# Adding the experts' output straight into the result, and a first stage that transposes raw rows

## The chip, the core and the metric

One core of a Trainium2 chip runs the whole program. The metric is the device time of one execution in microseconds, as the median of several runs; lower is better. PE is the matrix engine, DVE the vector engine, ACT the scalar engine, POOL GpSimd, SP the engine that mostly issues DMAs. A matmul reads a stationary and a moving operand from SBUF and writes to a PSUM bank.

## What is computed

A graph attention layer over 6250 nodes and 100000 edges (sorted by target) and a mixture of 8 experts, each with a residual; cut to what matters:

```python
def gnn(x, src, dst, W_src, W_dst, att_src, att_dst, ...):     # x: layer-normed, 6250 x 256
    h_src = (x @ W_src).reshape(n, 4, 64)
    a_src = einsum('nhc,hc->nh', h_src, att_src)
    a_dst = einsum('nhc,hc->nh', (x @ W_dst).reshape(n, 4, 64), att_dst)
    e = leaky_relu(a_src[src] + a_dst[dst], 0.2)
    p = exp(e - segment_max(e, dst)[dst])
    out = segment_sum(p / segment_sum(p, dst)[dst] * h_src[src], dst) + bias
    return prelu(layernorm(out) * ln_gamma + ln_beta)
def ffn(x, Wg, W1, b1, W2, b2, ...):                           # x: layer-normed
    values, index = top_k(x @ Wg + bg + bias, 2)
    combine = one_hot(index) * softmax(values)
    return sum_over_experts(combine * (relu(x @ W1 + b1) @ W2 + b2))
x = x + gnn(layernorm(x)); x = x + ffn(layernorm(x))
```

## The kernel before

The nodes are 49 tiles of 128 rows. The program has four blocks; between two of them all engines meet.

**First stage** (lines 210 to 475). SP loads x in 7 chunks of 7 tiles, two in flight. DVE takes the mean and variance of every tile, then one inverse root for all 49 (`inverse_root`, a bit trick and three Newton steps of small operations). Only then ACT normalises a tile into `xn` (L311), PE transposes it (L458), ACT rounds the result to `xTh` (L325), DVE takes the rest `xTl` (L425), PE multiplies both with the weights' high and low parts (L473, 264 columns: 256 of h and 8 attention sums), and DVE copies the bank to `hs` (L420) and `a_tab` (L421). SP stores each chunk to `h_src_table` (L285). At the end DVE and POOL find the largest attention sum over all nodes (`partition_all_reduce`, L353) and DVE makes the node tables.

**Wide check** (lines 478 to 556). A block in which every engine reads `is_wide`; only where the attention sums spread by more than 40 does it work out exact maxima. Here it does nothing.

**Edge loop** (lines 562 to 891). The edges are 98 steps of 1024. POOL gathers 8 x 128 rows per step out of `h_src_table` with indirect DMAs (L655) into one of 6 slots; DVE builds selection matrices and weights the rows, PE sums them by target. A step may gather once `msg_used` says that its slot is free.

**Experts** (lines 897 to 1586). The tiles are 7 groups of 7. For each group the lists of `AT` give the step number `n` at which each part of its preparation is issued: on DVE scale, bias, statistics, root, gamma, beta, negative and positive part; on POOL a DMA that adds x (L1081, groups 2 to 6); then on DVE second statistics and root, on PE transposes and the gate's logits (`columns`, `gate`), on DVE the choice of two experts, the places and the block table (L1356 to L1400), and on POOL 14 scatters of rows to `x_sorted` by expert (L1089). From step BLK0 = 31 on, step n also runs block b = n - BLK0 of 128 sorted rows: SP loads its rows five blocks ahead (`load_block`, L1040; the first of a group waits for all scatters of that group, L1033), PE transposes them and runs two layers (L1529 to L1531, L1553 to L1555), ACT scales the result into one of four `yb` (L1180), and POOL adds it by indirect DMA to `acc_dram` (L1100). There are 105 blocks: 7, 14, 14, 14, 14, 14 and 28 for groups 0 to 6. Every engine works its own list strictly in order.

```python
def add_block(b):
    pool.wait_ge(y_ready, b + 1)
    if b:
        pool.wait_ge(added, 16 * b)          # every earlier add has landed
    nc.gpsimd.indirect_dma_start(out=acc_dram, ...,
        in_=yb[:, b % YB, :], compute_op=ALU.add).then_inc(added, 16)
```

`x1`, the sum after the graph layer, is stored to `acc_dram` (L1019) before a group's blocks add to it. When all blocks are added, SP and ACT copy `acc_dram` to `out` in 14 DMAs (`copy_out`).

Of the kernel before, what the change touches and what calls it, by code (L numbers as in the profile page):

```python
# [49 lines left out]
BLK0 = 31  # L50
AT = [dict(scale=0, bias=1, stats=2, stats_b=3, root=4, norm=5, gamma=6, beta=7, neg=8, pos=9, add=10, columns=11,
           again=12, again_b=13, root2=14, second=15, first_expert=16, second_expert=17, shares=18, places=19),
      dict(scale=5, bias=5, stats=15, stats_b=15, root=20, norm=20, gamma=21, beta=22, neg=23, pos=24, add=25, columns=26,
           again=26, again_b=27, root2=28, second=29, first_expert=31, second_expert=32, shares=33, places=34),
      dict(scale=20, bias=20, stats=29, stats_b=30, root=33, norm=33, gamma=34, beta=34, neg=35, pos=35, add=35, columns=38,
           again=38, again_b=39, root2=39, second=40, first_expert=42, second_expert=43, shares=44, places=45)]
# [18 lines left out]
def inverse_root(nc, variance, roots, root_i, result):  # L75

    v, half_v, square = roots[:, 0, :], roots[:, 1, :], roots[:, 2, :]
# [18 lines left out]
def build_program(nc, x, src_idx, dst_part, dst_row, W_src, W_dst, att_src, att_dst, bias, ln_gamma, ln_beta,  # L96
# [21 lines left out]
    acc_dram = nc.dram_tensor("acc_dram", [NP_ + P, D], F32).ap()  # L118
    acc_tiles = acc_dram[0:NP_, :].rearrange("(t p) d -> p t d", p=P)
# [7 lines left out]
    with ExitStack() as whole:  # L127
# [40 lines left out]
        with ExitStack() as edge_ctx:  # L168
# [9 lines left out]
            gmax_all = sb("gmax_all", [P, 2, HEADS], F32, edge_ctx)  # L178
            shift_z = nc.alloc_sbuf_tensor_at("shift_z", [P, TILES, HEADS], F32, offset=w1_at + 4096)
# [29 lines left out]

            with ExitStack() as c:  # L210
# [42 lines left out]

                block = c.enter_context(nc.Block())

                def chunk_pairs(engine, run):

                    with engine.Fori(0, CHUNKS // 2) as i:
                        for u in range(2):
# [1360 lines left out]
```

## Time and profile before

| | before |
|---|---|
| median of 3 runs | 1903.37 us (1898.09 to 1908.88) |
| the profiled execution | 1905.33 us, span 1903.7 us |
| PE busy | 1299.7 us (68%) |
| DVE busy | 1078.3 us (57%) |
| POOL busy | 1064.4 us (56%) |
| ACT busy | 383.2 us (20%) |
[...]

The span goes from the first to the last instruction. A share of busy time is a mean over stages that have different limits, so each stage is read by itself. "Idle before" is the time an engine stood before instructions of a group, with what released it; "issue" is a release that the profile can't show.

### The profile page before, as it was taken

The page shows a single profiled execution, that of the slowest core. Times are in us where ns is not written, and L with a number is a line of the kernel's source. Part 1 is how long each engine was busy: PE and PEld are TensorE (multiplying, and loading weights), DVE is VectorE, ACT ScalarE, POOL GpSimd, SP SyncE. Part 2 cuts the span into 40 slices and gives each one's busy share as a digit, 9 for nine tenths or more (in the row PEclk, how much of TensorE's full clock was granted, in tenths as well). Part 3 has the DMA queues.
Part 4 walks back from the last instruction along what each step waited for, and adds up shares of the span by engine and source line. Part 5 has one row for each costly group of instructions (what it writes and reads, how often), then busy time and mean ns, then how long its engine had stood idle before and what let it go on. Part 6 is the DMA issues. An engine that isn't in the chain of part 4 may idle for free. (4 is left out here: it accounts for less than half of the span.)

```text
span 1903.7 us, 29401 instructions
## 1 busy us (share of the span) xinstructions
PE 1299.7 (68%) x7123; PEld 1035.9 (54%) x7124; DVE 1078.3 (57%) x2381; ACT 383.2 (20%) x1013; POOL 1064.4 (56%) x1024
## 2 busy tenths in 40 slices
PE   0845556666777677778877883347776868679990
PEld 0733445445555556566666663236565757567770
DVE  7665545656566666666776777745554646342220
ACT  0730000000000000000000001234343525244440
POOL 0027777777777777777777750442526263543331
PEclk9977878878887878888898996578888879799995
DMA  6235555555555455554555558424525353543335
GB/s 197 78 109 154 152 142 161 160 151 138 154 161 154 143 150 160 153 155 138 154 162 152 138 150 303 151 70 86 119 54 131 56 115 54 111 81 76 59 54 151
DMA packets 154973, 249.35 MB, mean 131 GB/s; under 512 B 37008, under 2 KB 104465, under 8 KB 153832
## 3 DMA queue, kind: packets, MB, share of 16 engines
q0 software_dynamic: 62016, 135.73, 29.6%
q1 hardware_dynamic: 79474, 84.29, 14.4%
q10 hardware_dynamic: 13334, 27.83, 4.4%
q14 instruction: 114, 0.93, 0.1%
q8 instruction: 35, 0.57, 0.1%
HBM read 193.65 MB, written 61.68 MB: 134 GB/s over the span
## 5 line engine op out<-in xcount | busy, mean ns | idle before, releaser
L655 POOL DMA_INDIRECT msg<-h_src_table,idx x784 | 761.7, 972 | 247.2 <-issue 247.2
L875 PE MATMUL ps_agg<-msg,sel_e 128*128 128x260 f32 x2336 | 646.1, 442 | 73.4 <-DVE sel_e L773 73.4
L875 PEld LDWEIGHTS ps_agg<-msg,sel_e 128*128 128x128 f32 x2336 | 511.4, 223 | 186.6 <-DVE sel_e L773 91.5
L1100 POOL DMA_INDIRECT acc_dram<-yb,xb x105 | 167.9, 1599 | 336.0 <-ACT yb L1180 174.8
L749 DVE TENSOR_TENSOR msg<-msg,ps_w 128x2048 f32<-128x2048 f32 x98 | 223.4, 2280 | 0.3 <-ACT ps_w L665 0.3
L773 DVE SCALAR_TENSOR_TENSOR sel_e<-ps_col,block_base,dst_f 128x1024 f32<-128x1024 f32 x146 | 187.2, 1282 | 35.8 <-issue 35.8
L665 ACT ACTIVATE ps_w<-score 128x32 f32<-128x32 f32 x98 | 19.7, 201 | 905.4 <-DVE score L743 905.4
L1404 DVE TENSOR_TENSOR xTl<-ps_x,xTh 128x256 fp32r<-128x256 f32 x105 | 44.4, 423 | 254.2 <-ACT xTh L1174 254.0
L852 PE MATMUL ps_tab<-node_parts,sel_n 128*128 x1168 | 51.4, 176 | 196.1 <-DVE sel_n L716 189.0
L716 DVE TENSOR_SCALAR sel_n<-row_b,node_id 128x1024 bf16<-128x1024 int16 x146 | 69.5, 500 | 182.1 <-issue 177.3
L1089 POOL DMA_INDIRECT x_sorted<-xn,slot_i x98 | 120.2, 1226 | 71.8 <-DVE slot_i L1349 43.4
L852 PEld LDWEIGHTS ps_tab<-node_parts,sel_n 128*128 128x128 bf16 x1168 | 38.8, 98 | 213.7 <-issue 211.1
L1553 PE MATMUL ps_y<-w2h,hh 128*128 x420 | 132.7, 316 | 0.0
L1555 PE MATMUL ps_y<-w2h,hl 128*128 x420 | 121.6, 290 | 0.0
L1554 PE MATMUL ps_y<-w2l,hh 128*128 x420 | 121.4, 289 | 0.0
L1529 PE MATMUL ps_h<-w1h,xTh 128*128 x210 | 95.0, 453 | 36.8 <-DVE xTl L1404 36.5
L1412 DVE TENSOR_TENSOR hl<-ps_t,hh 128x256 fp32r<-128x256 f32 x210 | 79.2, 419 | 58.7 <-ACT hh L1187 58.7
L1174 ACT CAST xTh<-ps_x 128x256 fp32r<-128x256 f32 x105 | 39.0, 371 | 274.8 <-PE ps_x L1515 274.8
L1530 PE MATMUL ps_h<-w1l,xTh 128*128 x210 | 90.1, 429 | 0.0
L1531 PE MATMUL ps_h<-w1h,xTl 128*128 x210 | 89.9, 428 | 0.0
L1553 PEld LDWEIGHTS ps_y<-w2h,hh 128*128 128x128 f32 x420 | 82.5, 197 | 13.3 <-issue 1.6
L1515 PE MATMUL ps_x<-ident,xb 128*128 128x128 f32 x210 | 44.4, 296 | 60.8 <-DMA xb<-x_sorted 60.6
(196 smaller groups left out, 1754.9 us busy)
## 6 DMA issues: line engine op xcount, KB each, us to landing
row_b<-dst SPq DMA_DIRECT2D x98, 256.0 KB, 3.6
xb<-x_sorted SPq DMA_DIRECT2D x105, 129.0 KB, 2.1
msg<-h_src_table,idx POOLq DMA_INDIRECT x784
h<-in_W ACTq DMA_DIRECT2D x32, 256.0 KB, 3.5
w_dram<-w2s SPq DMA_DIRECT2D x32, 256.0 KB
h_src_table<-hs SPq DMA_DIRECT2D x7, 910.0 KB, 4.2
xs<-in_x SPq DMA_DIRECT2D x7, 896.0 KB, 5.7
acc_dram<-S SPq DMA_DIRECT2D x7, 896.0 KB, 4.1
```

Of the source, the lines that this page charges most:

```text
L655: nc.gpsimd.indirect_dma_start(out=msg[u][:, r, :], out_offset=None, in_=table, in_offset=bass.IndirectOffsetOnAxis(ap=idx[:, u, r:r + 1], ...
L749: nc.vector.tensor_tensor(h4, h4, ps_w[:, u % 2, 0:ET * HEADS].rearrange("p (r h) -> p r h", h=HEADS).unsqueeze(3) .to_broadcast([P, ET, H ...
L773: nc.vector.scalar_tensor_tensor(out=sel_e[:, slot, :, :], in0=ps_col[:, 0:P].unsqueeze(1).to_broadcast([P, ET, P]), scalar=block_base[:, ...
L852: m = nc.tensor.matmul(bank[:, r * W:(r + 1) * W], sel_n[:, u % 2, slot, r * P:(r + 1) * P], node_parts[:, bass.ds(b, 1), :], start=False, ...
L875: m = nc.tensor.matmul(ps_agg[:, slot, 0:ROW], sel_e[:, slot, r, :], msg[u][:, r, :], start=r == 0, stop=r == ET - 1)
L1089: nc.gpsimd.indirect_dma_start(out=x_sorted, out_offset=bass.IndirectOffsetOnAxis(ap=slot_i[:, q, j:j + 1], axis=0), in_=xn2[:, q, j, :], ...
L1100: nc.gpsimd.indirect_dma_start(out=acc_dram, out_offset=bass.IndirectOffsetOnAxis(ap=xb[:, b % XB, D + 1:XW].bitcast(I32), axis=0), in_=yb ...
L1529: nc.tensor.matmul(ps_h[:], high, w1h[:, e, k, :], start=k == 0, stop=False)
L1530: nc.tensor.matmul(ps_h[:], high, w1l[:, e, k, :], start=False, stop=False)
L1553: nc.tensor.matmul(ps_y[:, 0:D], high, w2h[:, e, m, :], start=False, stop=False)
L1554: nc.tensor.matmul(ps_y[:, 0:D], high, w2l[:, e, m, :], start=False, stop=False)
L1555: i = nc.tensor.matmul(ps_y[:, 0:D], low, w2h[:, e, m, :], start=False, stop=m == KH - 1)
```

## The change

- **First stage.** All 7 loads of x are issued at once, and the indices and first row lists of the edge loop are loaded here as well. PE transposes raw x. Of the weights their column means are taken off (a product with a constant 1/256, `mean_of`), so that normalisation leaves only a factor per row, `rstd`, with which ACT empties the bank into `hs` (`scale_rows`). DVE has the statistics of the first chunk, and then works the others off between the tiles, with four inverse roots instead of one; the rounding of target rows, their bounds, the bias parts and the gate's mean are put between tiles as well. The loops are written out.
- **Wide check.** Its block is gone. The largest attention sum, the node tables and the check stand at the head of the edge loop's block; on POOL the all-reduce comes after the first step's 8 gathers and the check after five steps' gathers.
- **Adding.** `acc_dram` is gone: x1 is stored to `out`, the adds go to `out`, `copy_out` goes. There are two counters, for even and odd blocks. An add waits for the one two before it, and for the one just before it only at a group's first block, in group 0, and where the expert changes: that is a third column of the block table, which POOL loads into a register before each such wait. The unused places name rows of their own instead of a spare row, and the pads of the last group come out of SBUF.
- **Schedule.** BLK0 is 40. Group 1's choice, places and scatters and group 2's norm are ahead of block 0; later groups begin to scatter seven steps ahead of the step of their first load rather than four; the block table has a step of its own; two inverse roots of two groups are taken in one; the gate works in three steps with four `xTg` buffers instead of two.

```diff
-BLK0 = 31
+BLK0 = 40
-for begin in (36, 50, 64, 78):
-    AT.append(dict(scale=begin, bias=begin + 1, stats=begin + 2, stats_b=begin + 3, root=begin + 4, norm=begin + 5, gamma=begin + 7,
-                   beta=begin + 8, neg=begin + 9, pos=begin + 10, add=begin + 10, columns=begin + 13, again=begin + 13, again_b=begin + 14,
-                   root2=begin + 15, second=begin + 16, first_expert=begin + 18, second_expert=begin + 19, shares=begin + 20,
-                   places=begin + 21))
+for begin in (50, 64, 78, 92):
+    AT.append(dict(scale=begin - 10, bias=begin - 9, stats=begin - 8, root=begin - 6, norm=begin - 2, gamma=begin, beta=begin + 1,
+                   neg=begin + 2, pos=begin + 3, add=begin + 4, store=begin + 8, columns=begin + 7, again=begin + 7, root2=begin + 8,
+                   second=begin + 9, first_expert=begin + 10, second_expert=begin + 11, shares=begin + 12, places=begin + 12,
+                   scatter=begin + 13, table=begin + 13))
...
+                    def scale_rows(t):
+                        g, j = t // CH, t % CH
+                        act.wait_ge(h_done, t + 1)
+                        act.wait_ge(rstd_ready, 1 + sum(lo <= g for lo, _ in ROOT_CHUNKS[1:]))
...
+                        nc.scalar.activation(hs[:, (g % 2) * CH + j, :], ps_h[:, t % HB, 0:HR], ACT.Identity,
+                                             scale=rstd[:, t:t + 1]).then_inc(h_out, 1)
...
+                    nc.vector.tensor_tensor(w_aug[:], w_aug[:], ps_h[:, 0, 0:HR].unsqueeze(1).to_broadcast([P, KD, HR]), ALU.subtract)
...
+                    for u in range(SLOTS - 1):
+                        pool.wait_ge(idx_in[u], 16)
+                        gather(u)
+                        if u == 0:
+                            pool.wait_ge(gmax_ready, 1)
+                            nc.gpsimd.partition_all_reduce(gmax_all[:], gmax[:], P, bass.bass_isa.ReduceOp.max).then_inc(gmax_done, 1)
+                    with where_wide(pool):
...
+                    step(SLOTS - 1, SLOTS - 1, 0)
...
-                    pool.wait_ge(y_ready, b + 1)
                     if k == 0:
+                        pool.wait_ge(table_ready, g + 1)
                         x1_stored(pool, g)
-                    if b:
-                        pool.wait_ge(added, 16 * b)
+                    pool.wait_ge(y_ready, b + 1)
+                    if b >= 2:
+                        block_added(pool, b - 2)
+                    if b and (k == 0 or g == 0):
+                        block_added(pool, b - 1)
+                    elif b:
+                        least = 16 * ((b - 1) // 2)
+                        hold(pool, added[(b - 1) % 2], pool.value_load(btab[k:k + 1, g, 2:3], min_val=least, max_val=least + 16), pool_passed)
                     nc.gpsimd.indirect_dma_start(
-                        out=acc_dram, ...
+                        out=out, ...
...
-                copy_out(sp, 0)
-                sp.wait_ge(copied, 16 * 2 * GRP)
+                for u in range(3):
+                    sp.wait_ge(x1_out[u], 16 * len([g for g in range(GRP) if g % 3 == u]))
+                for b in (NBLK - 2, NBLK - 1):
+                    block_added(sp, b)
```

## Rows read from the trace of the kernel before

**Rows 1.** Stretches: length, busy PE, PEld, DVE, ACT, POOL, clock, DMA, GB/s.

```profile
0.00:51.70 51.70, 0.00 (x0) 0.01 (x1) 37.18 (x140) 1.25 (x1) 3.12 (x19) 1.00 0.56 182
51.70:116.90 65.20, 58.32 (x392) 50.39 (x392) 41.55 (x147) 48.49 (x105) 0.00 (x0) 1.00 0.25 86
...
128.20:1128.40 1000.20, 717.86 (x3607) 552.21 (x3608) 631.83 (x958) 52.96 (x225) 761.65 (x784) 0.84 0.54 153
...
1310.40:1747.20 436.80, 333.92 (x2038) 279.27 (x2037) 214.74 (x727) 184.46 (x454) 205.88 (x149) 0.86 0.42 88
1747.20:1858.60 111.40, 103.51 (x655) 84.42 (x654) 31.04 (x79) 51.96 (x132) 37.21 (x25) 1.00 0.36 57
...
1880.20:1903.70 23.50, 0.00 (x0) 0.00 (x0) 0.00 (x0) 0.00 (x0) 0.00 (x0) 0.50 0.86 273
```

**Rows 2.** Groups by line, projection: busy us, mean ns, idle before and its releaser.

```profile
L311 ACT ACTIVATE xn<-xs,nmr,rstd 128x256 f32 x49 | 28.1, 601 | 0.1
L420 DVE COPY hs<-ps_h 128x260 f32 x49 | 21.0, 428 | 19.4 <-PE ps_h L473 17.7
L425 DVE TENSOR_TENSOR xTl<-ps_T,xTh 128x256 fp32r<-128x256 f32 x49 | 20.5, 418 | 5.2 <-ACT xTh L325 5.1
```

**Rows 3.** Groups by line, POOL in the edge loop.

```profile
L655 POOL DMA_INDIRECT msg<-h_src_table,idx x784 | 761.7, 972 | 247.2 <-issue 247.2
```

**Rows 4.** Timeline of PE: two second layers in a row.

```profile
1782.10 0.28 PE L1548 MATMUL ps_y<-bias_rows,ones 3*128 x1
...
1785.99 0.28 PE L1548 MATMUL ps_y<-bias_rows,ones 3*128 x1
```

**Rows 5.** Waits in 1489:1579: who, for whom, us in total, times, longest.

```profile
PE ps_q L1486 <- DMA S<-in_x: 9.7, 1, 9.7
...
PE ps_h L1529 <- DVE xTl L1404: 8.8, 3, 4.9
```

**Rows 6.** Groups by line, POOL from block 7 to block 77.

```profile
L1100 POOL DMA_INDIRECT acc_dram<-yb,xb x70 | 113.3, 1618 | 207.6 <-ACT yb L1180 120.9 <-DMA acc_dram<-yb,xb 80.4 <-issue 6.4
L1089 POOL DMA_INDIRECT x_sorted<-xn,slot_i x70 | 84.3, 1205 | 25.5 <-issue 20.4 <-DVE slot_i L1349 5.1
```

**Rows 7.** Timeline of DVE, the weights' arrival: start, length, instruction, idle before.

```profile
13.74 0.69 DVE L381 TENSOR_TENSOR prod<-w_aug,att_b 128x512 f32<-128x512 f32 x1 [4.98 <-DMA att_b<-in_att_dst]
```

**Rows 8.** Page's DMA issues (KB, us to landing); POOL's timeline, first gather.

```profile
h_src_table<-hs SPq DMA_DIRECT2D x7, 910.0 KB, 4.2
...
128.17 1.30 POOL L655 DMA_INDIRECT msg<-h_src_table,idx  x1 [8.62 <-issue]
```

**Rows 9.** POOL's code change, the all-reduce, and the last stage's first IOTA.

```profile
L353 POOLq MODIFY_POOL_CONFIG  x2: 8/8/8, 4.7 to 4.7; - x2
...
119.15 0.40 POOL L353 PARTITION_ALL_REDUCE gmax_all<-gmax  x1 [114.39 <-DVE gmax L439]
...
1159.42 0.18 POOL L1068 IOTA tok<- 128x49 int32 x1 [7.11 <-issue]
```

**Rows 10.** Timeline: group 1's affine steps and second root; block 0's second layer.

```profile
1209.69 4.13 DVE L1279 TENSOR_TENSOR S<-S,vec 128x1792 f32<-128x1792 f32 x2
...
1226.51 0.17 DVE L1272 SCALAR_TENSOR_TENSOR nmr<-meanvar,rstd 128x7 f32<-128x7 f32 x1
...
1242.48 0.28 PE L1548 MATMUL ps_y<-bias_rows,ones 3*128 x1
```

**Rows 11.** Timeline of PE: the transpose of block 7's rows.

```profile
1288.26 0.47 PE L1515 MATMUL ps_x<-ident,xb 128*128 128x128 f32 x1 [24.02 <-DMA xb<-x_sorted]
```

**Rows 12.** SP's loads of a table value, one line: ns min/median/max.

```profile
L994 SPq TENSOR_LOAD <-btab x105: 262/270/1091, 1225.0 to 1844.4; - x105
```

**Rows 13.** Timeline of POOL, the last two adds, and POOL's closing drain.

```profile
1871.98 1.56 POOL L1100 DMA_INDIRECT acc_dram<-yb,xb  x1 [2.89 <-DMA acc_dram<-yb,xb]
1876.48 1.55 POOL L1100 DMA_INDIRECT acc_dram<-yb,xb  x1 [2.94 <-DMA acc_dram<-yb,xb]
...
L897 POOLq DRAIN  x1: 7070/7070/7070, 1876.3 to 1876.3; - x1
```

More of the change, by code:

```diff
@@ L49 @@
 XB, YB = 8, 4
-BLK0 = 31
[L51 to L56, printed above, removed]
@@ L75, in inverse_root @@
 def inverse_root(nc, variance, roots, root_i, result):
[L77 removed]
+    v, half_v, square = (roots[:, k] for k in range(3))
     dve = nc.vector
@@ L254, in build_program @@
+                STATS_AT = ([2] * 4 + [1] * 4 + [2] * 3 + [3] + [0] * 4 + [2] * 9 + [3])
+                assert sum(STATS_AT) == TILES - CH
                 block = c.enter_context(nc.Block())
-                def chunk_pairs(engine, run):
-                    with engine.Fori(0, CHUNKS // 2) as i:
-                        for u in range(2):
-                            run(i * 2 + u, u, i)
-                    for g in range(CHUNKS // 2 * 2, CHUNKS):
-                        run(g, 0, g // 2)
@@ new lines, in _ @@
+                    pe.wait_ge(mean_ready, 2)
+                    transpose(0)
+                    transpose(1)
+                    pe.wait_ge(wsum_ready, 1)
+                    for k in range(KD):
+                        i = nc.tensor.matmul(ps_h[:, 0, 0:HR], mean_of[:], w_aug[:, k, :], start=k == 0, stop=k == KD - 1)
+                    i.then_inc(mean_done, 1)
+                    pe.wait_ge(w_ready, 1)
+                    for t in range(TILES):
+                        if t + 2 < TILES:
+                            transpose(t + 2)
+                        project(t)
@@ L1045, in _ @@
                 for n in range(STEPS):
-                    for g in groups_at(n - 1, "add"):
+                    for g in groups_at(n, "store"):
                         store_x1(g)
@@ L1110, in _ @@
                     for part in range(5):
-                        for g in groups_at(n - part, "places"):
+                        for g in groups_at(n - part, "scatter"):
                             each = 3 if g >= DIRECT else TG
@@ new lines, in row_stats, with row_root @@
+                    for j in range(TG):
+                        nc.vector.bn_aggr(meanvar[:, norm, j, :], stats[:, norm, j, :])
+                def row_root(norms):
+                    dve.drain()
+                    for g, norm in norms:
+                        if norm == 1 and g:
+                            dve.wait_ge(xn2_ready, TG * g)
+                        if norm == 0 and g:
+                            dve.wait_ge(n1_done, TG * g)
+                    which = slice(0, 2) if len(norms) == 2 else slice(norms[0][1], norms[0][1] + 1)
+                    inverse_root(nc, meanvar[:, which, :, 1], roots[:, :, which, :], root_i[:, which, :], rstd[:, which, :])
+                    for g, norm in norms:
+                        less, ready = ((nmr1, n1_ready), (nmr, n2_ready))[norm]
+                        nc.vector.scalar_tensor_tensor(out=less[:], in0=meanvar[:, norm, :, 0], scalar=-1.0, in1=rstd[:, norm, :],
+                                                       op0=ALU.mult, op1=ALU.mult).then_inc(ready, 1)
```

665 lines of the change are left out of this document (356 added, 309 removed).

## The prediction, made before the changed kernel was run

> **What bounds the kernel now.** I read the page's 40 slices first. They fall into three stages, and each has another limit, so I cut the span with the view of stretches at the seams [rows 1]. The reader should see in it: 51.7 us in which PE does nothing while DVE is busy for 37.2; 65.2 us of projection; 1000.2 us of edge loop; then the experts, of which 436.8 us lie between the second layers of block 7 and block 77 and 111.4 us between those of blocks 77 and 104; and 23.5 us at the end in which no engine does anything and the DMA engines copy.
>
> First stage: the statistics of all 49 row tiles come before the first transpose. In the projection DVE waits for PE (17.7 us before the hs copies), and ACT normalises every tile, 601 ns each [rows 2].
>
> Edge loop: POOL. It issues 784 gathers of 972 ns, and its only idle time is the 0.3 us of issue between two [rows 3]. No gather waits for a slot. So whatever moves the first gather moves the whole stage, and whatever stops POOL in between is paid in full.
>
> Experts: PE can do a block in 3.88 us (two second layers in a row start at 1782.10 and 1785.99) [rows 4], yet 70 blocks took 436.8 us, 6.24 each, or 87.4 per group of 14 [rows 1]. Two kinds of wait take PE's time in one group: 9.7 us for the x rows that POOL's DMA adds, 8.8 us in three waits for DVE's xTl [rows 5]. POOL waited 80.4 us for the previous add to land and 120.9 us for ACT's result [rows 6]. I read that as a loop: adds are serial, scatters queue behind them, the row loads of the next group (L1028) and the x addition queue behind the scatters, PE starves, and the next adds come late.
>
> **The sum**, against the profiled execution's span of 1903.7 us (its time is 1905.3, that is 1.6 more, and the median of the runs is 1903.4).
>
> *First stage.* Raw x is transposed, the mean is taken out of the weights and rstd is applied when the bank is emptied, so the projection no longer waits for all statistics. DVE becomes the limit. It keeps the 37.2 us of the first stretch [rows 1] and the xTl subtractions, 20.5 us; it loses the hs copies, 21.0 us [rows 2]. It gains three more inverse roots (some 13 small operations at 0.17 to 0.24 us apart, about 3 us each, so 9), the mean's subtraction and seven small copies, 2 us. That is 69 us, with gaps 73. It starts when the first x chunk is there. I take 9 us; the weights released DVE at 13.7 before, with two loads ahead of them in ACT's queue that now stand behind [rows 7]. So DVE is through by 82, in tile 40. The last 8 or 9 tiles go at PE's pace, at most 58.3/49 = 1.19 us [rows 1]: 92. The last table store takes some 0.4 to issue and 4.2 to land [rows 8], and I take 2 for the seam and the way to the first gather (before, POOL stood 8.62 us ahead of it, for the rest of the check, a second seam and the index loads, which are now there early). First gather at 99 instead of 128.17 [rows 8]: 29 us. Bounds 92 and 106: below, if the PE rate is nearer 1.0 and the clock stays full; above, if the larger DVE pieces (row bounds, gate mean) that are now strung between the tiles each stop PE.
>
> *The wide check among the first gathers.* The all-reduce, the node tables and the clearing of the accumulator now run beside gathers. POOL needs a freed slot only after 40 gathers, 50 us in; DVE frees the first some 45 us in, so it is hidden, with little to spare: a further 5 us there would be paid one for one. But the all-reduce itself now stands in POOL's queue between gather 8 and gather 9. [...] Stage one and this together: 29 - 7 = 22.
> [...]
>
> *Before the first block.* BLK0 goes from 31 to 40: block 0 waits for group 1's choice, places and scatters and for all of group 2's norm. On DVE that puts between the point where group 1's second root is done (1226.5) and block 0's second layer (1242.5) [rows 10]: choice and places 9 us, statistics and root 6, ACT's norm 4, gamma, beta, negative and positive part 4 x 2.03 (4.13 for two) [rows 10]; less overlap, 24 us. So block 0 comes 24 later. In return the 24.0 us in which PE waited for block 7's rows [rows 11] go, since group 1's scatters no longer wait behind block work. Blocks 0 to 6 then go at DVE's pace, near 5 us: block 7 at 1301.5 in the old time base instead of 1310.4 [rows 1]. Gain 9, bounds 0 and 15.
>
> *Groups 1 to 5, 70 blocks.* PE's floor is 14 x 3.88 + about 10 of columns and gates = 65 per group. DVE has 53 us of work per group (its wide operations, the 14 x 1.3 of subtractions), spread so that the table no longer shares a step with places and gamma. POOL: 14 adds of 1.62 + 0.3, 14 scatters of 1.205 + 0.3, x addition and naming 3 [rows 6] = 51. The new adds wait only where expert or group changes, about 8 of 14 blocks; the rest overlap. Each inner add needs a value from the table: a load of 0.27 typical, 1.09 longest on SP [rows 12]; I take 0.5 with its compare, 7 a group. In the nine steps without scatters five adds still wait, 2.05 each (a period of 4.5, from 1871.98 to 1876.48 [rows 13], less what is issued): 10. Sum 68. The scatter steps alone, at 7.2 us against PE's 3.9, outrun the four result buffers and cost PE some 7: 65 + 7 = 72; with POOL's 68 the two agree at about 73. Gain 5 x (87.4 - 73) = 72. Bounds: 66 (PE's floor) and 80 (every add in the nine steps waits, 9 x 4.5, beside 36 in the scatter steps and 3); gain 107 to 37.
> [...]
>
> *Last group and end.* 27 periods of 3.88 are 104.8 instead of 111.4 [rows 1]: 6.5. The adds now keep up: the last is issued 3 us after block 104's second layer starts instead of 18 (1858.5 to 1876.48) [rows 13]: 15. The copies of 23.5 us go [rows 1], but POOL's closing DRAIN took 7.07 us from 1876.3 [rows 13] and now ends the program: 1883.4 + 0.3, so 20, not 23.5. Sum 41.5, bounds 32 and 46.
>
> 22 + 9 + 72 + 41.5 = 144.5: span 1759, time **1761**.
>
> **Rivals.**
> *A. PE is the limit throughout.* POOL is hidden once adds overlap, and a group costs 66. For it: in the last group, with little else on the engines, 27 blocks took 111.4 us although their adds were serial [rows 1]. Against it: POOL's 7.2 us scatter steps. 1761 - 5 x 7 = 1726.
> *B. The overlap doesn't come about* (a change in nearly every block, or two adds in flight land one after the other). The chain of adds stays serial: 81 per group and 4.45 per block at the end. 5 x 8 + (124.6 - 107.8) = 57 more: 1818. This is also the case that the change doesn't do what it says.
> *C. Slower.* The register load sits in POOL's queue ahead of each of 98 adds. Slack per block is small, so beyond 0.5 us nearly all is paid: 70 x y - 25 + 28 x (y - 0.6) = 144 gives y = 1.9. From 2.4 us per load the kernel is slower; at 3 us it takes about 1960. Rows of 0.27, and one of 1.09, speak against it.
> [...]
>
> **How the numbers follow.** The forecast with D 0.67, A 0.18, B 0.12, C 0.02, and 0.01 that gains and losses cancel. The range takes in the forecast's own bounds (first stage 7 either way, group 66 to 80) and A: 1712 to 1815. B lies just above and is left out. What a measurement can tell from no change here is about 0.5%, 10 us; so faster 0.96, same 0.01, slower 0.03.
>
> **What would show it.** First gather near 99; one gap of about 7 us between the eighth and ninth gather, no other; block 0 later and block 7 earlier relative to the last stage's start; 14-block periods near 73 with POOL nearly always busy in scatter steps; adds in pairs under 3.5 us apart; last DRAIN ends the span. It is wrong if PE's waits for added rows remain at 9 us, if the gathers stop for slots, or if register loads on POOL are longer than 1 us.

## The result, and the profile after

The changed kernel takes 1793.9 us (median of 4 runs, 1790.5 to 1795.3), the kernel before 1903.5 beside it (1898.1 to 1908.9). The ratio is **0.942**, 95% interval 0.939 to 0.945: faster by 110 us, where 142 were forecast (1761, range 1712 to 1815). The profiled execution's span is 1793.6 us, 110.1 less than before.

Stretches of the changed kernel, with the columns of [rows 1]: gathers from the first to the last, block 7 to block 77, block 77 to block 104, and what follows the last add.

```profile
99.00:1103.60 1004.60, 704.76 (x3593) 543.16 (x3594) 637.60 (x970) 52.77 (x225) 760.41 (x785) 0.84 0.53 151
1277.60:1679.60 402.00, 314.03 (x2000) 264.33 (x1999) 200.44 (x663) 179.80 (x442) 213.16 (x149) 0.89 0.46 95
1679.60:1781.50 101.90, 101.11 (x655) 85.30 (x654) 31.04 (x79) 51.95 (x131) 42.04 (x28) 1.00 0.41 66
1786.60:1793.60 7.00, 0.00 (x0) 0.00 (x0) 0.00 (x0) 0.00 (x0) 1.56 (x1) 0.50 0.32 37
```

The reader should see four terms of the 110.1. POOL's first instruction of the last stage is at 1129.1 instead of 1151.9: 22.8. Block 7's second layer comes 148.5 us after that start instead of 158.5: 10.0. The 70 blocks take 402 us instead of 437: 34.9. The rest, from block 77 to the end, takes 114.0 instead of 156.5: 42.5.

POOL's timeline around the first gathers, with what answers to [rows 8, 9]; in brackets the idle time ahead of an instruction, and what ended it:

```profile
98.98 1.20 POOL L617 DMA_INDIRECT msg<-h_src_table,idx  x1 [94.30 <-POOLq L220]
...
108.02 0.95 POOL L617 DMA_INDIRECT msg<-h_src_table,idx  x1 [0.30 <-issue]
114.72 0.39 POOL L632 PARTITION_ALL_REDUCE gmax_all<-gmax  x1 [5.75 <-issue]
115.31 1.19 POOL L617 DMA_INDIRECT msg<-h_src_table,idx  x1 [0.20 <-issue]
...
1138.33 0.18 POOL L1112 IOTA tok<- 128x49 int32 x1 [7.34 <-issue]
```

The first gather is at 98.98, and the only hole in the gathers stands ahead of the all-reduce, 5.75 us. The idle times ahead of the 783 gathers behind the first sum up to 238.4 us, 0.30 each, all of them issue: no gather waits for a slot.

PE's waits from block 7 to block 77: who for whom, us in total, times, longest. First the kernel before, in its stretch of 1310.4 to 1747.2:

```profile
PE ps_h L1529 <- DVE xTl L1404: 34.1, 12, 5.0
PE ps_q L1486 <- DMA S<-in_x: 33.9, 4, 9.8
PE ps_x L1515 <- DMA xb<-x_sorted: 30.3, 6, 11.6
```

And the changed kernel:

```profile
PE ps_q L1563 <- DMA S<-in_x: 52.4, 4, 13.8
PE ps_x L1592 <- DMA xb<-x_sorted: 16.0, 2, 15.1
PE ps_g L1579 <- DVE both L1372: 9.4, 5, 1.9
PE ps_h L1606 <- DVE xTl L1484: 9.3, 4, 2.6
```

This is where the missing 37 us are. The wait for DVE's xTl went from 34.1 to 9.3, as it should. But the wait for the x rows that POOL's DMA adds did not go: it **grew** from 33.9 to 52.4, four times 13.1 us, at blocks 17, 31, 45 and 59. And one wait of 15.1 for block rows is left, at block 66. PE's idle time falls by 15 us only (102.9 to 88.0). The other 20 are busy time of PE (333.9 to 314.0), and about half of that is no gain of these blocks: one group's gate and most of its transposes, 38 matmuls or some 10 us, now stand ahead of block 7. The rest are shorter matmuls, at a granted clock of 0.89 instead of 0.86 [rows 1].

The stall at block 31, timeline of the changed kernel. DVE's wide operations (the four that apply scale, bias and the two parts of the activation to a whole group, 128x1792) and POOL's queue on one time axis:

```profile
1382.66 2.03 DVE L1328 TENSOR_TENSOR S<-S,vec 128x1792 f32<-128x1792 f32 x1
1382.75 3.42 POOL L1150 DMA_INDIRECT out_x<-yb,xb  x1 [0.30 <-issue]
1386.47 0.98 POOL L1133 DMA_INDIRECT x_sorted<-xn,slot_i  x1 [0.30 <-issue]
1387.41 2.03 DVE L1332 SCALAR_TENSOR_TENSOR X<-S,vec 128x1792 f32<-128x1792 f32 x1
1387.76 2.51 POOL L1133 DMA_INDIRECT x_sorted<-xn,slot_i  x1 [0.30 <-issue]
...
1391.29 2.03 DVE L1337 SCALAR_TENSOR_TENSOR S<-S,X 128x1792 f32<-128x1792 f32 x1
1391.84 2.97 POOL L1150 DMA_INDIRECT out_x<-yb,xb  x1 [0.30 <-issue]
...
1405.47 1.61 POOL L1150 DMA_INDIRECT out_x<-yb,xb  x1 [0.39 <-issue]
1406.46 2.41 POOL L1125 DMA_DIRECT2D S<-in_x  x1
...
1416.38 1.12 PE L1563 MATMUL ps_q<-ident,S 128*128 128x128 f32 x4 [13.54 <-DMA S<-in_x]
```

Two things are to be read here. DVE had the rows for the x addition ready at 1393.3 (end of L1337), but POOL, without a pause, still had two adds and five scatters ahead of it, and issued it at 1406.5; it landed 9.9 us later, and PE had stood for 13.5. And each of POOL's DMA instructions that begins while a wide operation of DVE runs is longer by about what is left of that operation: 3.42 and 2.97 instead of 1.56, 2.51 instead of 0.96. The scatter at 1386.47 began first and is not.

The end of the program, with what answers to [rows 13]:

```profile
1784.75 1.57 POOL L1150 DMA_INDIRECT out_x<-yb,xb  x1 [3.00 <-DMA out_x<-yb,xb]
1786.62 1.56 POOL L1150 DMA_INDIRECT out_x<-yb,xb  x1 [0.30 <-issue]
```

And POOL's closing drain, one line's instructions (ns, start):

```profile
L941 POOLq DRAIN  x1: 7687/7687/7687, 1785.7 to 1785.7; - x1
```

The last two adds are a pair, 1.87 us apart instead of 4.50, and POOL's drain ends the program.

### The profile page after: what moved, and what is told of

The parts are those of the page before. It is cut to its first block and busy times, and to the rows that moved or that the text cites. A ratio compares the mean times of both kernels' runs of the same rounds, so it can differ in the third digit from the quotient of the medians.

```text
span 1793.6 us, 29171 instructions
## 1 busy us (share of the span) xinstructions
PE 1270.4 (71%) x7127; PEld 1018.9 (57%) x7128; DVE 1058.6 (59%) x2316; ACT 372.8 (21%) x1007; POOL 1075.6 (60%) x1025
## 5 line engine op out<-in xcount | busy, mean ns | idle before, releaser
L617 POOL DMA_INDIRECT msg<-h_src_table,idx x784 | 760.0, 969 | 332.7 <-issue 238.4
L919 PE MATMUL ps_agg<-msg,sel_e 128*128 128x260 f32 x2336 | 635.4, 437 | 72.8 <-DVE sel_e L813 72.8
L919 PEld LDWEIGHTS ps_agg<-msg,sel_e 128*128 128x128 f32 x2336 | 504.4, 220 | 181.8 <-DVE sel_e L813 90.4
L1150 POOL DMA_INDIRECT out_x<-yb,xb x105 | 174.4, 1661 | 261.1 <-DMA out_x<-yb,xb 120.6
L789 DVE TENSOR_TENSOR msg<-msg,ps_w 128x2048 f32<-128x2048 f32 x98 | 223.4, 2280 | 0.3 <-ACT ps_w L655 0.3
L896 PE MATMUL ps_tab<-node_parts,sel_n 128*128 x1168 | 52.4, 176 | 189.0 <-DVE sel_n L756 181.5
L756 DVE TENSOR_SCALAR sel_n<-row_b,node_id 128x1024 bf16<-128x1024 int16 x146 | 70.1, 504 | 181.4 <-issue 181.4
L1133 POOL DMA_INDIRECT x_sorted<-xn,slot_i x98 | 124.8, 1274 | 74.3 <-DVE slot_i L1398 45.0
L1492 DVE TENSOR_TENSOR hl<-ps_t,hh 128x256 fp32r<-128x256 f32 x210 | 79.4, 420 | 63.3 <-ACT hh L1235 63.3
L1606 PE MATMUL ps_h<-w1h,xTh 128*128 x210 | 90.1, 429 | 27.8 <-DVE xTl L1484 26.9
L1563 PE MATMUL ps_q<-ident,S 128*128 128x128 f32 x98 | 21.3, 348 | 106.0 <-DVE S L1343 53.6
L1630 PEld LDWEIGHTS ps_y<-w2h,hh 128*128 128x128 f32 x420 | 80.7, 192 | 13.1 <-issue 1.1
```

The costliest lines, as they stand in the source:

```text
L617: nc.gpsimd.indirect_dma_start(out=msg[u][:, r, :], out_offset=None, in_=table, in_offset=bass.IndirectOffsetOnAxis(ap=idx[:, u, r:r + 1], ...
L789: nc.vector.tensor_tensor(h4, h4, ps_w[:, u % 2, 0:ET * HEADS].rearrange("p (r h) -> p r h", h=HEADS).unsqueeze(3) .to_broadcast([P, ET, H ...
L919: m = nc.tensor.matmul(ps_agg[:, slot, 0:ROW], sel_e[:, slot, r, :], msg[u][:, r, :], start=r == 0, stop=r == ET - 1)
L1133: nc.gpsimd.indirect_dma_start(out=x_sorted, out_offset=bass.IndirectOffsetOnAxis(ap=slot_i[:, q, j:j + 1], axis=0), in_=xn2[:, q, j, :], ...
L1150: nc.gpsimd.indirect_dma_start(out=out, out_offset=bass.IndirectOffsetOnAxis(ap=xb[:, b % XB, D + 1:XW].bitcast(I32), axis=0), in_=yb[:, b ...
L1606: nc.tensor.matmul(ps_h[:], high, w1h[:, e, k, :], start=k == 0, stop=False)
```

## Experiments

All ratios are against the kernel before, run beside each (medians 1908.8 to 1912.3), since its times there lie 0.3 to 0.5% above those of the first result; 0.001 is 1.9 us. The changed kernel itself is 0.942. Groups are the five times 14 blocks from block 7 to block 77, from second layer to second layer. The fifth has no x addition in it.

| kernel | ratio (95%) | groups, us | blocks 77 to 104 |
|---|---|---|---|
| before | 1 | 96.6, 88.2, 89.9, 88.4, 73.6 | 111.4 |
| changed | 0.942 (0.939 to 0.945) | 81.2, 81.7, 81.7, 81.2, 76.2 | 101.9 |
| xadd_early | 0.925 (0.923 to 0.928) | 74.5, 75.0, 74.8, 72.8, 74.5 | 101.9 |
| pads_late | 0.934 (0.931 to 0.936) | 81.2, 81.5, 82.7, 78.8, 63.6 | 102.0 |
| serial_adds | 0.955 (0.952 to 0.958) | 81.3, 83.2, 80.7, 78.7, 76.1 | 121.3 |
| no_reduce | 0.935 (0.932 to 0.937) | 81.6, 81.5, 82.9, 78.4, 75.2 | 102.0 |
| scat_late | 0.942 (0.940 to 0.945) | 80.7, 82.1, 82.8, 78.4, 81.5 | 101.9 |
| xadd_scat | 0.936 (0.934 to 0.938) | 80.2, 78.0, 78.8, 75.4, 83.1 | 101.9 |
| preload | 0.935 (0.933 to 0.938) | 81.4, 77.7, 82.7, 78.6, 74.8 | 102.0 |
| best | 0.924 (0.922 to 0.926) | 78.3, 77.6, 79.0, 78.5, 68.6 | 101.9 |
| xadd_two | 0.928 (0.926 to 0.930) | 76.0, 74.8, 75.5, 74.7, 76.6 | 101.9 |
| no_lock | 0.927 (0.925 to 0.929) | 74.7, 75.3, 74.8, 74.7, 75.7 | 101.9 |
| copies_back | 0.950 (0.948 to 0.953) | 81.5, 81.1, 83.2, 78.5, 74.8 | 102.0 |
| together | 0.913 (0.912 to 0.914) | 72.4, 72.3, 72.1, 74.1, 64.6 | 102.0 |

The first row holds something that the mean of 87.4 a group hid: the fifth group was at 73.6 already. The change took 9.3 us off each of the first four groups and made the fifth 2.6 longer.

**1. The x addition one step earlier** in POOL's queue, at the head of that step: two adds and two scatters that stood ahead of it now stand behind it.

```diff
                 for n in range(STEPS):
+                    for g in groups_at(n + 1, "add"):
+                        if g >= DIRECT:
+                            add_x(g)
                     b = block_of(n - 1)
...
-                    for g in groups_at(n, "add"):
-                        if g >= DIRECT:
-                            add_x(g)
```

> The only edit: POOL issues the DMA that adds x one step earlier, ahead of that step's add and scatters. In the changed kernel PE stands 13 us at block 17, 31, 45 and 59 for these rows; DVE had them ready for the addition some 13 us before POOL issued it. Theory 1 (the addition is late because it stands behind scatters and adds in POOL's queue): it goes out about 12 us earlier, the four stalls shrink from 16 to some 4 us above a normal period, the groups from 81.5 to about 69.5: 1794 - 4 x 12 = 1746. Theory 2 (POOL's throughput in the scatter steps is the limit, whatever the order): the scatters and adds come later by as much, PE stops for result buffers instead, groups stay at 79 to 82: 1785 to 1795. Theory 3 (the landing is the limit: 10 us, and it grows when scatters run beside it): the DMA is issued earlier but takes 15 to 20 us, 1770 to 1785.

Measured: 0.925, 32 us less. The stall at block 31 in the timeline:

```profile
1396.74 1.79 POOL L1125 DMA_DIRECT2D S<-in_x  x1
...
1405.81 1.11 PE L1563 MATMUL ps_q<-ident,S 128*128 128x128 f32 x4 [7.26 <-DMA S<-in_x]
```

The wait falls from 52.4 to 24.0 us in four, and a group from 81.5 to 74.3. Theory 1 is right in kind and too large in size, 12 us a group for the 7.2 that came: the addition goes out 8.6 us after DVE's end at 1388.2, not at once, since 12 of the 14 scatters are still ahead of it. The place in the queue costs at least 7 us a group; throughput alone (theory 2) would have left it at 81, and the landing of about 9 us is no longer than before (theory 3).

**2. Padding stores three steps later** on SP.

```diff
-                    for g in groups_at(n, "places"):
+                    for g in groups_at(n - 3, "places"):
                         if g == GRP - 1:
                             fill_pads()
```

> The only edit: in SP's order the eight padding stores of the last group stand three steps later, behind three more row loads. In the changed kernel PE stands 15 us at block 66 for the rows of block 69, whose load stands behind the padding stores, which wait for DVE's last table (SP waits 25.7 us for it). If that order is the cause the stall at block 66 goes and the time is 1794 - 14 = 1780, as long as the pads are in place when the last group's first block is loaded. If the rows are late for another reason (the store queue, the table itself), the stall stays: 1794.

Measured: 0.934, 17 us less by the ratio; the fifth group falls from 76.2 to 63.6. SP's wait for the last table goes from 25.7 to 9.0 us, and PE's wait for block rows from 16.0 to 3.0. So most of the 15 us at block 66 (12.6 in the group) come from the order on SP: rows of block 69 behind stores that nobody needs before block 77.

**3. Adds strictly one after the other.**

```diff
-                    if b and (k == 0 or g == 0):
+                    if b:
                         block_added(pool, b - 1)
-                    elif b:
-                        least = 16 * ((b - 1) // 2)
-                        hold(pool, added[(b - 1) % 2], pool.value_load(btab[k:k + 1, g, 2:3], min_val=least, max_val=least + 16), pool_passed)
```

> Every add of a block waits for the one before it, as in the kernel before; the register load from the table goes too. The prediction's rival B prices the loss of the overlap at 57 us: 81 per group and 4.45 per block at the end, 1818 against its own 1761. By the trace of the changed kernel groups are at 81 already with the overlap, so in the middle the stalls at the x addition would become longer (a serial chain of 4.5 per add through the five scatter steps and the steps after them): +5 to +8 a group, and +15 at the end (27 x 0.57): 1794 + 30 + 15 = 1839. If the register load and the table were costing as much as the overlap saves, the time is unchanged, 1790 to 1800.

Measured: 0.955, 24 us more. But all of it is at the end: blocks 77 to 104 take 121.3 instead of 101.9, and the last add is issued 18.4 us after block 104's second layer instead of 5.1. The 70 blocks in the middle take 399.9 us with serial adds, 401.9 with overlapping ones. **The overlap of the adds brings nothing in the middle of this schedule.** The edit also takes out the register load ahead of an add, which could have hidden a gain. The traces speak against it: in the scatter steps around block 31 POOL stands 0.30 to 0.39 us ahead of an add with the load and 0.30 to 0.56 without it, and in neither run does an add there wait for the one before. Expected were 25 to 40 us more; that fell. Whether the overlap would count in the middle once the x addition comes in time wasn't tried.

**4 and 5. The all-reduce among the gathers**: replaced by a copy (no_reduce), and called once more, early, on a cleared tile (preload).

```diff
-                            nc.gpsimd.partition_all_reduce(gmax_all[:], gmax[:], P, bass.bass_isa.ReduceOp.max).then_inc(gmax_done, 1)
+                            nc.gpsimd.tensor_copy(gmax_all[:], gmax[:]).then_inc(gmax_done, 1)
```

> The all-reduce among the first gathers is replaced by a copy of the local maxima (so each partition shifts by its own maximum: this part of the computation is left out). In the changed kernel the gap between the eighth and ninth gather is 6.3 us, 5.75 of it issue ahead of an instruction of 0.4 us. If that gap is a code change of POOL that the reduction brings: first stage and edge loop end 6 us earlier, 1788. If it is paid anyway at a later custom instruction (the first one of the last stage already takes 7.3), nothing or little: 1790 to 1794; and if the changed code must be fetched back, the gap at the last stage's IOTA shrinks too: 1781.

```diff
                     nc.gpsimd.memset(gmax_all[:], 0.0).then_inc(consts, 1)
+                    nc.gpsimd.memset(gmax[:], 0.0)
+                    pool.drain()
+                    nc.gpsimd.partition_all_reduce(gmax_all[:], gmax[:], P, bass.bass_isa.ReduceOp.max)
```

> The only edit: an all-reduce of a cleared tile on POOL at 4.7 us, whose result nothing uses, while POOL has 94 us of idle time; the real one stays among the gathers. [...] Then the gap among the gathers shrinks to below 1 us, and the edge loop ends some 6 us earlier: ratio 0.942 - 0.003 = 0.939, or near the 0.935 of the run without the all-reduce. The gap of 7.3 us at the last stage's IOTA stays, off the path. [...]

POOL's timeline with the copy:

```profile
107.62 0.95 POOL L617 DMA_INDIRECT msg<-h_src_table,idx  x1 [0.30 <-issue]
108.58 0.19 POOL L632 COPY gmax_all<-gmax 128x8 f32<-128x8 f32 x1
108.94 0.98 POOL L617 DMA_INDIRECT msg<-h_src_table,idx  x1 [0.17 <-issue]
...
1124.87 0.18 POOL L1112 IOTA tok<- 128x49 int32 x1
```

And with the early call:

```profile
4.62 0.10 POOL L362 MEMSET gmax<- 128x8 f32 x1
15.86 0.40 POOL L364 PARTITION_ALL_REDUCE gmax_all<-gmax  x1 [11.14 <-issue]
...
108.36 0.95 POOL L620 DMA_INDIRECT msg<-h_src_table,idx  x1 [0.30 <-issue]
109.36 0.32 POOL L635 PARTITION_ALL_REDUCE gmax_all<-gmax  x1
109.84 0.96 POOL L620 DMA_INDIRECT msg<-h_src_table,idx  x1 [0.16 <-issue]
```

The ninth gather is at 108.9 and 109.8 instead of 115.3, and both ratios are 0.935. The ratios give 13 to 14 us less, with some 7 of uncertainty either way; 5.5 to 6.4 of it is the hole, by the traces, and the rest isn't explained. A pair of records on POOL, MODIFY_POOL_CONFIG, moves with the hole: it is at 109.0 in the changed kernel, at 4.9 with the early call, and at neither place with the copy. So the hole comes with the first all-reduce: 5.75 us among the gathers, or 11.14 after the records at 4.9. After the early call the eight gathers between don't bring it back: POOL stands 0.05 us ahead of the second all-reduce. The last stage's IOTA has such a pair too, with a gap behind it: at 1152.3 in the kernel before (7.11 us), at 1131.0 in the changed one (7.34), at 1124.6 with the early call (7.8). Without any all-reduce this pair is gone as well, and the gap with it. It is off the path: block 0 comes 113.6 us after the stage's start without it, 112.7 with it. What POOL does in these gaps no run shows; "code change", in [rows 9] and in the expectations, is no more than a name for the records and the gap behind them.

**6 and 7. Scatters two steps later**, alone (scat_late) and with the early x addition (xadd_scat).

```diff
-               second=begin + 9, first_expert=begin + 10, second_expert=begin + 11, shares=begin + 12, places=begin + 12,
-               scatter=begin + 13, table=begin + 13))
+               second=begin + 9, first_expert=begin + 10, second_expert=begin + 11, shares=begin + 12, places=begin + 12,
+               scatter=begin + 15, table=begin + 13))
```

> The only edit: the scatters of groups 2 to 6 stand two steps later in POOL's order; the x addition stays where it is, so three of the five scatter portions stand behind it or with it instead of none. Theory 1 (POOL's queue ahead of the x addition makes the rows late): with six scatters fewer ahead of it (6 x 1.5 = 9 us) the stalls of 16 us shrink to about 7, as with the x addition issued early (12 to 13.7 us periods): 0.9254 of the kernel before, within 0.005. Theory 2 (throughput of POOL): the time stays at 0.942.

> Both: the x addition one step earlier, ahead of that step's work, and the scatters two steps later. In the run with the early addition alone it still went out 8.6 us after DVE had its rows ready, landed in 8.8 us, and PE waited 7.3 us. With six scatters fewer ahead of it, it should go out within 1 to 2 us of DVE's step, and the rest of the stall (7 us in four groups) goes: groups at 67 to 68, near the 66 that the prediction took for PE alone; 0.9254 - 4 x 6.5/1900 = 0.912. If the landing grows beside scatters, or the result buffers run out in the steps that now hold the scatters, groups stay at 73 to 75 and the ratio at 0.92 to 0.926.

Both expectations fell. Alone it changes nothing (0.942): the first four groups stay, since the x addition keeps its place behind 12 of the 14 scatters (the scatters of its own step go ahead of it, which the expectation overlooked), and in the fifth a new stop of 6 us appears at block 74. With the early addition, the ratio is worse than with that alone (0.936 against 0.925). PE's waits, blocks 7 to 77, of xadd_scat:

```profile
PE ps_x L1592 <- DMA xb<-x_sorted: 49.1, 10, 14.7
...
PE ps_q L1563 <- DMA S<-in_x: 2.7, 1, 2.7
```

The wait for x rows is gone and has come back as a wait for block rows, 49.1 us instead of 16.0: now the scatters are late, and with them the next group's first rows. The run **best** joined these two edits with the padding stores and the early all-reduce.

> The three edits of POOL's and SP's order (x addition one step earlier, scatters two steps later, padding stores three steps later) with the early call of the all-reduce. If the pieces add: 0.912 for the first two, 0.008 for the padding stores (15 us at block 66), 0.003 for the code change: 0.90 of the kernel before, near 1715 us. If they share a limit (PE's floor of 66 per group would be reached before the padding stores are saved), 0.905 to 0.912.

It measured 0.924, not 0.90: the fifth group gained, the other four stand at 78 because of the late scatters.

**8. The x addition two steps earlier**, scatters in place (the first edit with n + 2 for n + 1).

> The x addition two steps earlier in POOL's order than in the changed kernel, ahead of the add and scatters of the step before the previous run's place; scatters where they were. In the run with it one step earlier, DVE had the rows at 1388.2, POOL reached that older place at 1389.0, the one that was used at 1396.7; landing took 8.8 us, PE waited 7.3. So the addition goes out 7 to 8 us earlier without POOL waiting for DVE, and lands just before PE asks: groups of 67 to 68 instead of 75, and 0.9254 - 4 x 6.5 / 1900 = 0.912. The run with scatters moved two steps later showed the other side: what is taken off the x addition is put onto the next group's first rows (7 to 10 us). Here the last five scatters come at most 3 us later than in the run with one step, not 12, so that limit should not bind; if it does, PE waits for xb rows instead and the ratio stays at 0.920 to 0.926.

0.928, again no gain over one step. PE's wait for block rows, and POOL's timeline at the x addition:

```profile
PE ps_x L1592 <- DMA xb<-x_sorted: 40.3, 5, 15.3
```

```profile
1380.00 2.79 POOL L1150 DMA_INDIRECT out_x<-yb,xb  x1 [0.30 <-issue]
...
1389.35 1.78 POOL L1125 DMA_DIRECT2D S<-in_x  x1 [2.08 <-DVE S L1337]
1391.43 1.67 POOL L1150 DMA_INDIRECT out_x<-yb,xb  x1 [0.30 <-ACT yb L1228]
```

The addition waits only 2.1 us for DVE and PE never waits for x rows; but the add behind it goes out 11.4 us after the one before. Rows of new blocks are loaded only into buffers that an add has freed, and PE now stops 5.5 to 6.8 us for them, at block 16, 30, 44 and 58. So the order decides which wait is seen, and what is behind both is POOL's **backlog**: in the scatter steps it has 5 adds and 14 scatters, 34 us by the timeline of the changed kernel (1372.5 to 1406.5), while PE needs 5 x 3.9 = 19.4 for its blocks.

**9. DVE's wide operations taken off POOL's back.**

```diff
+                def same_time(g):
+                    for j in range(6):
+                        i = nc.vector.bn_stats(stats[:, 0, j, :], S[:, g % 3, j, 0:D])
+                    return i
...
                     dve.drain()
+                    if g >= DIRECT:
+                        return same_time(g)
```

(in affine, negative_part and positive_part alike, the last with its signal)

> For groups 2 to 6 the four wide operations on DVE (gamma, beta, negative and positive part) are replaced by six row statistics each, which take the same 2.0 us of DVE but read one operand only; this part of the computation is left out. In the changed kernel every scatter above 1.5 us (14 of 56, up to 2.6) and every add above 2 us (8) lies over one of these wide operations or over the two of the next group, and is longer by the time that they share; all others take 0.95 to 1.0 and 1.6. Theory (POOL stands while DVE runs an operation with two inputs from SBUF): scatters and adds over the four steps take 0.97 and 1.6 again, POOL reaches the x addition some 5 to 6 us earlier, and the stalls of 16 us shrink by that: 0.942 - 4 x 5.5 / 1900 = 0.930. Rival (POOL is slowed by its own descriptors or by traffic on the DMA engines): scatters of 1.6 to 2.6 us stay, and so does the time.

Groups by line, POOL, blocks 7 to 77. The changed kernel:

```profile
L1150 POOL DMA_INDIRECT out_x<-yb,xb x70 | 119.9, 1712 | 170.0 <-issue 103.4 <-DMA out_x<-yb,xb 65.5 <-ACT yb L1228 1.2
L1133 POOL DMA_INDIRECT x_sorted<-xn,slot_i x70 | 85.3, 1219 | 21.3 <-issue 21.0 <-ACT yb L1228 0.3
```

With row statistics in place of the wide operations:

```profile
L1150 POOL DMA_INDIRECT out_x<-yb,xb x71 | 113.8, 1603 | 166.5 <-issue 95.5 <-DMA out_x<-yb,xb 63.3 <-ACT yb L1228 7.7
L1133 POOL DMA_INDIRECT x_sorted<-xn,slot_i x70 | 69.4, 991 | 21.3 <-issue 20.4 <-ACT yb L1228 0.9
```

The mean scatter falls from 1.22 to 0.99 us, the mean add from 1.71 to 1.60, with DVE as busy as before. That is 14 x (0.23 + 0.11) = 4.7 us less work for POOL in a group, and the first four groups lose 6.6: 0.927, 29 us less. The rival (traffic, descriptors) is out. The stall at the x addition falls to 8 us (32.5 in four). The run leaves out part of the computation, so rows may go to other experts than before; POOL's waits for an earlier add are nearly the same, 63.3 and 65.5 us.

One rival is left by this run: it took away the second input, and with it the long single instruction and its wide result (six row statistics of some 0.4 us for one operation of 2.03). The edge loop of the changed kernel settles that:

```profile
511.38 2.28 DVE L789 TENSOR_TENSOR msg<-msg,ps_w 128x2048 f32<-128x2048 f32 x1
512.49 0.95 POOL L617 DMA_INDIRECT msg<-h_src_table,idx  x1 [0.30 <-issue]
514.72 0.69 DVE L832 TENSOR_TENSOR w2s<-h,w2s 128x512 fp32r<-128x512 f32 x1
514.99 1.24 POOL L617 DMA_INDIRECT msg<-h_src_table,idx  x1 [0.30 <-issue]
```

L789 is longer than the wide operations and writes more, but its second input comes from PSUM: the 171 gathers that begin while it runs take 0.94 to 0.95 us, every one. L832 and its like take 0.69 us with both inputs in SBUF: the 36 gathers that begin more than 0.1 us before their end take 1.02 to 1.43. So the two inputs from SBUF do it, and not length or output. They aren't the only thing that does: of 57 gathers that begin in the one-input L756 (int16 to bf16, 0.5 us) the longest takes 1.19.
POOL is held, and DVE is not: an add of 1.56 that began 0.09 us after an operation of 2.03 took 3.42 us, but of the changed kernel's 44 two-input operations of 128x1792, 36 began while POOL issued an indirect DMA, and all 44 took 2.02 to 2.03 us.

**10. The copies put back.** Adds and rows go to a DRAM buffer, which is copied at the end.

```diff
-                        out=out, out_offset=bass.IndirectOffsetOnAxis(ap=xb[:, b % XB, D + 1:XW].bitcast(I32), axis=0),
+                        out=acc_dram, out_offset=bass.IndirectOffsetOnAxis(ap=xb[:, b % XB, D + 1:XW].bitcast(I32), axis=0),
...
-                for b in (NBLK - 2, NBLK - 1):
-                    block_added(sp, b)
+                copy_out(sp, 0)
+                sp.wait_ge(copied, 16 * 2 * GRP)
```

> The adds and the rows they are added to go to a buffer in DRAM again, and 14 copies bring it to the output when all adds have landed; all else as in the changed kernel. The prediction gives the missing copies 20 us: 23.5 us of copying, less what POOL's last drain (7.1 us) now shows. So 1794 + 20 = 1814 on the chip of the first result, a ratio of 0.942 + 0.0105 = 0.952. Rival: adds that land in the output instead of the buffer cost more or less themselves; then the periods of the last group (3.88) change.

Measured: 0.950, 15 us more by the ratio, whose uncertainty is about 7; by the traces 31.6 us from block 104's second layer to the end instead of 12.1, so 19.5. Blocks 77 to 104 keep their 102.0. The 20 of the prediction stand.

**11. What paid, in one kernel.**

```diff
                         add_block(b)
...
+                    for g in groups_at(n + 2, "add"):
+                        if g >= DIRECT:
+                            add_x(g)
                     for part in range(5):
```

(with the edits of 2 and the early call of 5)

> The edits that paid, in one kernel: the x addition between the add and the scatters of the step two before its place in the changed kernel (half a step earlier than in the first of these runs, half a step later than in the second), the padding stores three steps later, and the early call of the all-reduce; the scatters where they were. If the limits are independent: 0.9254 - 0.008 (padding) - 0.006 (code change) = 0.911, and another 0.003 to 0.008 if the place between the two removes part of both waits (7.3 us for the x rows in one, 5.5 to 7.7 us for freed row buffers in the other): 0.904 to 0.911. If POOL's backlog in the scatter steps (5 adds and 14 scatters in 36 us against 19.4 us of PE) is the limit whatever the order, groups stay at 75 and the ratio is 0.911 to 0.914.

Measured: **0.913**, 1745.3 us beside 1912.3, the fastest version. PE's waits from block 7 to block 77:

```profile
PE ps_x L1595 <- DMA xb<-x_sorted: 16.9, 5, 4.5
PE ps_h L1609 <- DVE xTl L1487: 12.7, 5, 3.1
PE ps_g L1582 <- DVE both L1375: 9.4, 5, 1.9
```

No wait for x rows is left, and some 4 us a group for freed buffers. The first four groups take 72.7 on average, 9 less than in the changed kernel, and 1.6 and 2.5 less than with the two neighbouring places. Independent limits would have given 0.910, before the gain of the place itself. The measured 0.913 is nearer to the backlog as the common limit, but the 0.003 between them lie within the uncertainty of the ratios that make up the sum.

## Why the prediction was right or wrong

- **First stage.** Right, with its pieces: DVE is through its list by 79.7 with 41 tiles done (82 and tile 40 said), PE ends the projection at 92.1 (92), the first gather is at 98.98 (99). DVE takes 414 ns for xTl, ACT 377 to round and 481 to empty the bank; the hs copies on DVE are gone. DVE began 2 us sooner than said; the gate's mean, one piece of 3.88 on DVE, stopped PE for 2.9 at 78.6, which the sum had only in its upper bound.
- **The all-reduce among the gathers.** No run shows the 7 us that the sum takes off for it; the changed kernel showed 5.75 of gap and 0.39 of all-reduce in its place, and in no_reduce and preload the gap is gone. Stage one with this: 22.8, for 22.
- **Clearing of the accumulator and tables hidden.** Right: no gather waits for a slot.
- **Before the first block.** Right within its bounds: block 0 is 22 us later against the stage's start (24 said), block 7 is 10 us earlier (9 said).
- **Groups 1 to 5.** This is the step that failed: 34.9 us gained, not 72, and just below its own lower bound of 37. I priced the scatter steps' backlog at "some 7" us of full result buffers, 65 + 7 = 72, and let the 9.7 us wait for x rows go with the serial adds. The runs showed two errors. First, the loop that I read from [rows 6] (serial adds hold up scatters, these hold up the rows) is not what costs time: with serial adds the 70 blocks take the same 400 us. What costs, by the runs with its place moved, is that the x addition stands at the end of a queue of 5 adds and 14 scatters which takes 34 us while hardly any add waits; the new schedule puts all of the scatters ahead of it, and the wait grew to 13.1. Second, the sum had no term for the rows of block 69 behind the padding stores, 15 us in the fifth group. And one price of 73 from a mean of 87.4 was put on unlike groups: the first four stood at 90.8 on average and came to 81.5, the fifth stood at 73.6 and came to 76.2. The time still fell inside its range, since the other three terms held.
  When both are taken away the first four groups are at 72.1 to 74.1 and the fifth at 64.6. That the first four meet the 73 is partly luck: the 7 us a group that the sum gave to full result buffers are, in that run, waits of PE for freed row buffers, for xTl and for the gate (16.9, 12.7 and 9.4 us in five groups). "Wrong if PE's waits for added rows remain at 9 us" was the right thing to watch.
- **POOL held by DVE.** The sum took the mean scatter, 1.205, for every scatter, with no term for those that begin while DVE runs an operation with two inputs from SBUF. The mean did stay (1.219), but it is made of 0.96 and of 1.6 to 2.6, the long ones all in the steps where POOL has no slack, and adds are stretched now too (1.62 to 1.71). Taking these operations away is worth 29 us (0.927 against 0.942), so they should have had a price of their own.
- **Last group and end.** Right in sum: 9.5 + 12.8 + 20.2 = 42.5 for 41.5, with its pieces up to 3 off (6.5, 15 and 20 said): blocks come every 3.77 us instead of 3.88, and the last add is issued 5.1 us after block 104's second layer instead of 3. With the copies put back the third piece is 19.5 longer. With serial adds the first two are 32.7 longer, more than the 22.3 between the two kernels; why isn't known.
- **Rivals.** A, PE at 66 a group throughout, did not come about: the first four groups are at 72 even in the fastest version, and only the fifth, which has no x addition, went below it (63.6 and 64.6). B gave 1818 for adds that stay serial; the run with serial adds has 0.955, which on the scale of the first result is 1817. That they meet is luck: B put 40 us of its 57 into the middle, which is no slower with serial adds, and started from 1761. C did not occur: the register load is 0.29 us, with 0.15 and 0.02 for its compare and check, for the 0.5 assumed. D, under which the all-reduce costs the gathers nothing, neither: the gap of 5.75 us is paid.

What stays open: which part of the new order brought DVE's xTl wait down from 34.1 to 9.3 us wasn't taken apart, nor were the edits of the first stage, of which only the sum is measured. Larger rings of result and row buffers, which would carry more of POOL's backlog, weren't tried.

## What to carry to other kernels

Before pricing a wait that is said to go, list what is queued ahead of the transfer that ends it, at the new place, with durations: here 34 us of work against 19 us of PE. Where moving a transfer in such a queue only changes which wait is seen, the queue's backlog is the cause, and the best place of those tried here was between the two waits. A mean duration hides instructions that were held: look at the long instances and at what runs when they begin. A mean over groups hides a group that has another limit: price each kind by itself. An all-reduce on POOL with such a gap ahead of it is best called once early, while POOL has nothing to do: here the gap among the gathers fell from 5.75 us to 0.05.

## What the runs showed of the hardware

- An indirect DMA instruction on POOL that begins while DVE runs an operation with two inputs from SBUF is held until about its end: 0.96 becomes up to 2.6 us, 1.56 up to 3.42. Six row statistics in its place, 2.06 us in all, do not do that (mean scatter 0.99, mean add 1.60), nor does an operation of 2.28 us with one input in PSUM (gathers of 0.94 to 0.95). DVE's operation is not lengthened: all 44 took 2.02 to 2.03 us.
- With the records MODIFY_POOL_CONFIG POOL stood 5.75 us ahead of the all-reduce among the gathers, 7.34 ahead of the last stage's first IOTA, and 11.14 ahead of an all-reduce called at 4.9 us. After that early call the later all-reduce, behind eight gathers, had a gap of 0.05 us and no such record.
- POOL's closing drain was 7.07 us in the kernel before and 7.69 in the changed one, where the last add was issued 0.9 us after the drain is recorded to start.
